# Listed edges' fields: broadcast matmuls on TensorE replaced by a store to memory and broadcast loads

## Chip, core and metric

One core of one Trainium2 chip runs one program. The metric is the time of one execution on the device in microseconds (us); "before" is the median of three timed runs. All engine times below are from one further execution, taken with the hardware profiler.

## What is computed

A graph attention layer, a residual and a layer norm over x (4096 x 512), with a 0/1 matrix `adj` (4096 x 4096, ones on the diagonal, other ones with chance 0.000488) and a list of 10000 edges, whose attention scores count only where `adj` has a one. Cut to what matters:

```python
q = (x[sub] @ Wq.T + bq).reshape(-1, 8, 64)
k = (x[obj] @ Wk.T + bk).reshape(-1, 8, 64)
att = ((q * k).sum(-1) / np.sqrt(64)).T
scores = zeros((8, 4096, 4096)).at[:, sub, obj].set(att)
scores = where(adj == 0, -inf, scores);  scores[:, i, i] = 1e-07
attn = softmax(scores, axis=2)
x = layernorm(x + (attn.sum(axis=0) / 8) @ x)
```

So nearly every row is a mean over its neighbours with equal weights. Only the rows that are the source of a listed edge that exists (a "live" edge) need real scores; they are corrected afterwards.

## The kernel before

**The dense part.** x is split into two float16 halves, `x_hi` and `x_lo`. The 4096 output rows go in 8 groups (0 to 7) of four blocks of 128. Groups 0 and 1 run interleaved; groups 2 to 7 run one after another in `multiply_group` on TensorE (PE), each in 8 chunks `c` of adj: per chunk 4 blocks x 4 tiles x 2 halves, 32 matmuls of 512 columns (L1285, L1286), adding in PSUM banks `ps_g`. VectorE (DVE) compares each chunk of adj with one (`find_edges`, L578) and counts neighbours (L591, L595); ScalarE (ACT) scales the result to `sel` (L1086), PE's weights. After a group ACT and DVE turn the banks into finished rows. SyncE (SP) loads the chunks, four buffers deep.

**The edge part** works on tiles of 128 live edges, one edge per lane; the loops over `tiles` take the number of tiles from the data, and the trace shows each loop body once. Its steps are written by hand between chunks: each engine runs its own list in order, and semaphores tie the lists together.

- Group 4: `edge_list` makes the list of live edges: `src` (source row), `key`, `edge_sb`. GpSimd (POOL) then gathers both ends' rows of x (L419, L407).
- Group 5, after chunk 4 on PE: `edge_products` (L1321, L1326) multiplies them with Wq and Wk; DVE's `edge_scores` (L729 to L738) makes the eight scores `att`.
- Group 6 on DVE, after chunk 1: `edge_maxima`. Eleven fields per edge (8 scores, source, key, running number) go to `field_out` (L754 to L759). PE's `edge_spread` (L1312), which stands after chunk 6 of group 5, multiplies each field, broadcast over 128 columns, with an identity matrix, so that every lane gets all 128 edges' values: the scores in `ps_a`, the other three in `ps_b`, copied to `spread_sb` (L761). DVE then compares all pairs (L764 to L782) and takes the highest score of each source row. ACT makes exponentials (L1139 to L1141).
- Group 6 on DVE, after chunk 3: `edge_sums` adds the exponentials of edges with one source (L828 to L832) by a matmul (L1350) that PE has after chunk 2. It needs the sources in all lanes again: `offer_sources` (L807) hands a column to PE, `spread_sources` (L1312) spreads it, `take_sources` (L812) copies it back. The loops offer and spread one column ahead, so with one tile each place spreads twice.
- Group 7: `coefficients` waits for the counts of PE's chunk 4 (L490 to L501). `edge_weights` looks up two numbers per source row: `mark_lane` (L838 to L842) makes a one-hot matrix `hot`, PE turns it (`turn_home`, L1356), `take_home` (L856) copies it to `look`, and PE's `edge_lookup` (L1363), after block 1 of chunk 4, multiplies with it. `edge_parts` (pairs again, L908; matmul L1373 after block 1 of chunk 5) corrects the rows; POOL scatters them (L450, L457), ACT loads the last group's rows back (L1192), and DVE mixes them with PE's last banks (L530).

## Time and profile before

| | |
|---|---|
| median of three runs | 474.92 us (474.28 to 476.53) |
| profiled execution, its time | 475.47 us |
| its span, first to last instruction | 473.7 us |
| mean granted TensorE clock | 0.996 |
| PE busy | 462.7 us, 98% of the span |
| DVE / ACT / POOL busy | 309.2 / 243.8 / 136.0 us |
| DMA | 107.35 MB, mean 227 GB/s |

The busy share says which engine is full; the chain that ended last says whose work the end followed; the waits say who was held up and by whom; the timeline gives start, duration and, in brackets, the idle time ahead of an instruction and its releaser. The profiled execution took 0.55 us more than the median, and 1.8 us lie outside its span.

### The profile page before, as it was taken

The page shows a single profiled execution, that of the slowest core. Times are in us where ns is not written, and L with a number is a line of the kernel's source. Part 1 is how long each engine was busy: PE and PEld are TensorE (multiplying, and loading weights), DVE is VectorE, ACT ScalarE, POOL GpSimd, SP SyncE. Part 2 cuts the span into 40 slices and gives each one's busy share as a digit, 9 for nine tenths or more (in the row PEclk, how much of TensorE's full clock was granted, in tenths as well). Part 3 has the DMA queues.
Part 4 walks back from the last instruction along what each step waited for, and adds up shares of the span by engine and source line. Part 5 has one row for each costly group of instructions (what it writes and reads, how often), then busy time and mean ns, then how long its engine had stood idle before and what let it go on. Part 6 is the DMA issues. An engine that isn't in the chain of part 4 may idle for free.

```text
span 473.7 us, 6223 instructions
## 1 busy us (share of the span) xinstructions
PE 462.7 (98%) x2234; PEld 212.8 (45%) x2234; DVE 309.2 (65%) x553; ACT 243.8 (51%) x389; POOL 136.0 (29%) x114
## 2 busy tenths in 40 slices
PE   8999999999999999999999999999999999999993
PEld 3444444444444444444454444444454444444441
DVE  6889999952946824857588337841569570785536
ACT  2453777724693942862328437840428580765302
POOL 1003888888888876000020000000002000010012
PEclk9999999999999999999999999999999999999998
DMA  8979999573593993882239966960408691771445
GB/s 282 346 244 419 354 352 322 189 251 97 145 360 120 348 344 109 279 343 89 90 104 335 385 250 264 352 263 1 172 15 258 234 388 44 256 245 57 91 112 155
DMA packets 32721, 107.35 MB, mean 227 GB/s; under 512 B 4850, under 2 KB 4975, under 8 KB 24754
## 3 DMA queue, kind: packets, MB, share of 16 engines
q1 hardware_dynamic: 20338, 86.87, 49.8%
q10 hardware_dynamic: 8912, 17.57, 10.3%
q0 software_dynamic: 3440, 2.51, 4.0%
q8 instruction: 18, 0.29, 0.2%
q14 instruction: 13, 0.11, 0.1%
HBM read 90.05 MB, written 17.30 MB: 227 GB/s over the span
## 4 chain that ended last, share of the span: by engine, by line
PE 84%; DVE 6%; DMA 4%; issue 2%; SPq 1%; ACT 1%; DVEq 0%
PE ps_g L1285 33%; PE ps_g L1286 33%; PE ps_g L1206 6%; DMA adj_raw<-adj_t 4%; PE ps_a L1206 3%; PE ps_a L1326 2%; PE ps_b L1206 1%; PE ps_cnt L1206 1%; DVE x_lo L610 1%; DVE ind L578 1%; SPq L340 1%; PE ps_g L1259 1%; PE ps_g L1258 1%; ACT sel L1086 1%; DVE y_row L514 1%
## 5 line engine op out<-in xcount | busy, mean ns | idle before, releaser
L1285 PE MATMUL ps_g<-x_hi,sel 128*128 128x512 f16 x768 | 291.0, 379 | 0.7 <-ACT sel L1086 0.7
L1286 PE MATMUL ps_g<-x_lo,sel 128*128 128x512 f16 x768 | 291.0, 379 | 0.0
L1086 ACT ACTIVATE sel<-ind,down 128x512 bf16<-128x512 bf16 x246 | 155.1, 708 | 101.7 <-DVE ind L578 78.7
L399 POOL DMA_INDIRECT adj_val_space<-adj_t,adj_index_space x80 | 119.7, 1497 | 64.5 <-DVE adj_index_space L644 40.4
L1285 PEld LDWEIGHTS ps_g<-x_hi,sel 128*128 128x128 bf16 x768 | 75.2, 98 | 90.5 <-ACT sel L1086 1.2
L1286 PEld LDWEIGHTS ps_g<-x_lo,sel 128*128 128x128 bf16 x768 | 75.1, 98 | 89.4 <-issue 0.7
L578 DVE TENSOR_SCALAR ind<-adj_raw 128x2048 bf16<-128x2048 f32 x62 | 77.0, 1244 | 19.1 <-ACT sel L1086 9.0
L595 DVE TENSOR_TENSOR count<-count,ind 128x2048 bf16<-128x2048 bf16 x50 | 61.2, 1225 | 1.6
L1065 ACT ACTIVATE x_hi<-x_space,up 128x512 f16<-128x512 f32 x32 | 20.8, 712 | 38.7 <-DVE up L628 38.7
L514 DVE SCALAR_TENSOR_TENSOR y_row<-g_row,w_off,x_row 128x512 f32<-128x512 f32 x28 | 20.7, 740 | 23.8 <-ACT x_row L1134 13.7
L426 POOL COPY ends<-edge_sb 128x2 int32<-128x2 int32 x1 | 0.2, 182 | 106.1 <-DVE row_top L790 106.1
L1206 PE MATMUL ps_g<-x_lo,sel 128*128 128x512 f16 x112 | 28.7, 379 | 0.0
L1206 PE MATMUL ps_g<-x_hi,sel 128*128 128x512 f16 x112 | 26.0, 379 | 1.6 <-ACT sel L1086 1.4
L1124 ACT ACTIVATE g_row<-ps_g 128x512 f32<-128x512 f32 x24 | 13.6, 590 | 23.3 <-PE ps_g L1286 22.9
L1134 ACT ACTIVATE x_row<-x_row,w_self 128x512 f32<-128x512 f32 x32 | 20.4, 710 | 8.8 <-DVE w_self L501 5.9
L490 DVE COPY nd_row<-diag 128x4 f32<-128x4 f32 x8 | 1.8, 227 | 35.4 <-PE ps_cnt L1273 35.4
L1103 ACT ACTIVATE y_row<-y_row,shift,rstd 128x512 f32<-128x512 f32 x31 | 22.7, 800 | 1.8 <-DVE shift L556 1.8
L610 DVE SCALAR_TENSOR_TENSOR x_lo<-x_space,up,x_hi 128x512 f16<-128x512 f32 x32 | 22.1, 747 | 0.0
L617 DVE TENSOR_REDUCE row_max<-x_space 128x4 f32<-128x2048 f32 (+1 forms) x11 | 18.7, 1700 | 3.4 <-DMA x_space<-x 3.4
L1109 ACT ACTIVATE std<-sq_sum,eps_col 128x4 f32<-128x4 f32 (+1 forms) x9 | 2.7, 297 | 34.5 <-DVE sq_sum L547 34.5
L517 DVE BATCH_NORM_STATS2 stats<-y_row 128x6 f32<-128x512 f32 x28 | 19.4, 694 | 1.0
L407 POOL DMA_INDIRECT x_space<-g_table,g_ends x2 | 1.9, 946 | 59.1 <-DMA g_table<-g_row 58.8
(254 smaller groups left out, 319.7 us busy)
## 6 DMA issues: line engine op xcount, KB each, us to landing
adj_raw<-adj_t SPq DMA_DIRECT2D x62, 1024.0 KB, 7.2
x_row<-x SPq DMA_DIRECT2D x8, 1024.0 KB, 5.5
x_space<-x SPq DMA_DIRECT2D x7, 1024.0 KB, 14.0
g_table<-g_row ACTq DMA_DIRECT2D x7, 1024.0 KB, 4.7
out<-y_row ACTq DMA_DIRECT2D x7, 1024.0 KB, 10.9
adj_raw<-adj_t SPq DMA_DIRECT2D x8, 256.0 KB, 5.2
adj_val_space<-adj_t,adj_index_space POOLq DMA_INDIRECT x80, 5.3
row_table<-x_row ACTq DMA_DIRECT2D x1, 1026.0 KB, 7.9
```

What stands on the lines that cost most here:

```text
L399: pool.indirect_dma_start(out=adj_val[:, c:c + 1], out_offset=None, in_=adj_flat, in_offset=bass.IndirectOffsetOnAxis(ap=adj_index[:, c:c ...
L514: nc.vector.scalar_tensor_tensor(y_row[:, k], g_row[:, k], w_off[:, n:n + 1], x_row[:, k, 0:H], ALU.mult, ALU.add).then_inc(y_made, 1)
L578: nc.vector.tensor_scalar(ind[:, s % IND_BUFS], adj_raw[:, b], 1.0, None, ALU.is_equal).then_inc(ind_made, 1)
L595: nc.vector.tensor_tensor(total, total, ind[:, s % IND_BUFS], ALU.add).then_inc(ind_added, 1)
L610: nc.vector.scalar_tensor_tensor(x_lo[:, n], x_raw[:, n // TC % X_BUFS, n % TC], up[:, n:n + 1], x_hi[:, n], ALU.mult, ALU.subtract).then_ ...
L1065: nc.scalar.activation(x_hi[:, n], x_raw[:, n // TC % X_BUFS, n % TC], ACT.Copy, scale=up[:, n:n + 1]).then_inc(hi_made, 1)
L1086: nc.scalar.activation(sel[:, s % SEL_BUFS, t], ind[:, s % IND_BUFS, t], ACT.Copy, scale=down[:, n:n + 1]).then_inc(sel_made, 1)
L1103: nc.scalar.activation(y_row[:, k], y_row[:, k], ACT.Identity, bias=shift[:, k:k + 1], scale=rstd[:, k:k + 1]).then_inc(out_made, 1)
L1134: nc.scalar.activation(x_row[:, k, 0:H], x_row[:, k, 0:H], ACT.Copy, scale=w_self[:, n:n + 1]).then_inc(xpart_made, 1)
L1206: last = nc.tensor.matmul(banks[g][k], sel[:, b, t, k * P:(k + 1) * P], x_part[:, n], start=start, stop=False)
L1285: nc.tensor.matmul(ps_g[k][:], w, x_hi[:, n], start=(n == 0), stop=False)
L1286: last = nc.tensor.matmul(ps_g[k][:], w, x_lo[:, n], start=False, stop=(n == NT - 1))
```

## The change

The eleven fields of a tile are put into `field_out` at the end of `edge_scores`, as soon as the scores are there. POOL stores them to a table in memory, `field_table`, and the sources also to `src_table`. It then loads the tile's fields back with a broadcast, so that each of the 128 lanes gets all 128 x 11 values in `fields` (720,896 bytes written). `edge_maxima` reads them there, each field with a step of 11 values, in place of PSUM and `spread_sb`. The two later spreads become loads of one row of `src_table` to all lanes: `src_row` for `edge_sums` and again for `edge_parts`, `look_row` for the lookup. The lookup matrix is made in `mark_home` from `look_row` by a comparison with the lane's number, with no transpose. PE loses `edge_spread`, `spread_sources` and `turn_home`; nothing is added there. POOL's list gains two stores and four loads. The diff, cut to its core (semaphores and renamed scratch tiles left out):

```diff
-        spread_sb = pair_space[:, (HEADS + 1) * P:(HEADS + 4) * P]
+        src_row, look_row = (pair_space[:, (HEADS + i) * P:(HEADS + i + 1) * P] for i in (1, 2))
+        fields = x_space[:, 0].rearrange("p t h -> p (t h)")[:, 0:P * (HEADS + 3)].rearrange("p (e f) -> p e f", f=HEADS + 3)
         same, younger, apart, pair_out = (pair_space[:, (HEADS + i) * P:(HEADS + i + 1) * P] for i in (4, 5, 6, 7))
-        hot, look = younger, apart
+        look_lane, look = younger.bitcast(I32), apart
...
-            pool.sem_inc(att_made, 1)
+            pool.sem_inc(field_room, 1)
+            pool.sem_inc(row_room, 1)
+            pool.sem_inc(look_room, 1)
...
-                pool.wait_ge(att_made, a + 1)
...
-                pool.drain()
+
+                pool.wait_ge(fields_made, a + 1)
+                pool.sem_inc(fields_seen, 1)
+                pool.dma_start(field_table[bass.ds(a, 1)].rearrange("o p f -> p (o f)"), field_out[:]).then_inc(field_sent, 16)
+                pool.dma_start(src_table[bass.ds(a, 1)].rearrange("o p -> p o"),
+                               field_out[:, HEADS:HEADS + 1]).then_inc(field_sent, 16)
+
+                pool.wait_ge(field_sent, 32 * a + 32)
+                pool.sem_inc(fields_seen, 1)
+
+            def spread_row(dst, a):
+                return pool.dma_start(dst, src_table[bass.ds(a, 1)].rearrange("o p -> (o p)").partition_broadcast(P))
+
+            with pool.Fori(0, tiles) as b:
+
+                pool.wait_ge(field_room, b + 1)
+                pool.sem_inc(fields_seen, 1)
+                pool.dma_start(fields.rearrange("p e f -> p (e f)"),
+                               field_table[bass.ds(b, 1)].rearrange("o p f -> (o p f)").partition_broadcast(P)).then_inc(spread, 16)
+            with pool.Fori(0, tiles) as a:
+
+                pool.wait_ge(row_room, a + 1)
+                pool.sem_inc(fields_seen, 1)
+                spread_row(src_row, a).then_inc(row_in, 16)
...
+                pool.wait_ge(look_room, a + 1)
+                pool.sem_inc(fields_seen, 1)
+                spread_row(look_row, a).then_inc(look_in, 16)
+
+            pool.wait_ge(sums_made, 1)
+            with pool.Fori(0, tiles) as a:
+                spread_row(src_row, a).then_inc(part_row_in, 16)
...
-                                        ALU.mult, ALU.mult).then_inc(att_made, 1)
+                                        ALU.mult, ALU.mult)
+                dve.drain()
+                nc.vector.tensor_copy(field[:, 0:HEADS], heads(att, a))
+                nc.vector.tensor_copy(field[:, HEADS:HEADS + 1], one(src, a))
+                nc.vector.tensor_copy(field[:, HEADS + 1:HEADS + 2], one(key, a))
+                nc.vector.tensor_copy(field[:, HEADS + 2:HEADS + 3], one(seq, a))
+                dve.drain()
+                nc.vector.tensor_copy(field_out[:], field[:]).then_inc(fields_made, 1)
...
-                nc.vector.tensor_copy(field[:, 0:HEADS], heads(att, b))
-                nc.vector.tensor_copy(field[:, HEADS:HEADS + 1], one(src, b))
-                nc.vector.tensor_copy(field[:, HEADS + 1:HEADS + 2], one(key, b))
-                nc.vector.tensor_copy(field[:, HEADS + 2:HEADS + 3], one(seq, b))
-                dve.drain()
-                nc.vector.tensor_copy(field_out[:], field[:]).then_inc(fields_made, 1)
-                dve.wait_ge(spread, b + 1)
-                nc.vector.tensor_copy(spread_sb, ps_b[:, 0:3 * P])
-                dve.drain()
+                dve.wait_ge(spread, 16 * b + 16)
+                dve.sem_inc(row_seen, 1)
                 with dve.Fori(0, tiles) as a:
-                    nc.vector.tensor_scalar(same, spread_sb[:, 0:P], one(src, a), None, ALU.is_equal)
-                    nc.vector.tensor_scalar(younger, spread_sb[:, 2 * P:3 * P], one(seq, a), None, ALU.is_lt)
+                    nc.vector.tensor_scalar(same, fields[:, :, HEADS], one(src, a), None, ALU.is_equal)
+                    nc.vector.tensor_scalar(younger, fields[:, :, HEADS + 2], one(seq, a), None, ALU.is_lt)
...
-                    for i in range(2):
-                        nc.vector.tensor_tensor(pair_att[:, 4 * i:4 * i + 4], ps_a[:, i].rearrange("p (h e) -> p h e", e=P),
-                                                apart.unsqueeze(1).to_broadcast([P, 4, P]), ALU.add)
+                    nc.vector.tensor_tensor(pair_att[:, 0:HEADS], fields[:, :, 0:HEADS].rearrange("p e h -> p h e"),
+                                            apart.unsqueeze(1).to_broadcast([P, HEADS, P]), ALU.add)
...
-        def offer_sources(dve, a, offered):
-
-            nc.vector.tensor_copy(field_out[:, 0:1], one(src_wide, a)).then_inc(offered, 1)
-
-        def take_sources(dve, a, spread):
-
-            dve.wait_ge(spread, a + 1)
-            nc.vector.tensor_copy(spread_sb[:, 0:P], ps_b[:, 0:P])
-            dve.drain()
...
-            take_sources(dve, 0, row_spread)
...
-                offer_sources(dve, a + 1, row_field)
+                dve.wait_ge(row_in, 16 * a + 16)
+                dve.sem_inc(row_seen, 1)
...
-                take_sources(dve, a + 1, row_spread)
-
-        def mark_lane(dve, a):
-
-            nc.vector.tensor_scalar(home_i[:, 0:1], edge_sb[:, bass.ds(a, 1), 0], P - 1, None, ALU.bitwise_and)
-            dve.drain()
-            nc.vector.tensor_copy(home[:, 0:1], home_i[:, 0:1])
-            dve.drain()
-            nc.vector.tensor_scalar(hot, lane[:], home[:, 0:1], None, ALU.is_equal).then_inc(hot_made, 1)
-
-        def mark_block(dve, a):
-
-            nc.vector.tensor_scalar(home_i[:, 1:2], edge_sb[:, bass.ds(a, 1), 0], P.bit_length() - 1, None,
+                dve.sem_inc(row_room, 1)
+            dve.sem_inc(sums_made, 1)
+
+        def mark_home(dve, a):
+
+            dve.wait_ge(look_in, 16 * a + 16)
+            nc.vector.tensor_copy(look_lane, look_row)
+            nc.vector.tensor_scalar(block_i[:], edge_sb[:, bass.ds(a, 1), 0], P.bit_length() - 1, None,
                                     ALU.logical_shift_right)
             dve.drain()
-            nc.vector.tensor_copy(home[:, 1:2], home_i[:, 1:2])
-            dve.drain()
-            nc.vector.tensor_scalar(block_mark, lane[:, 0:NT], home[:, 1:2], None, ALU.is_equal)
-
-        def take_home(dve, a):
-
-            dve.wait_ge(hot_turned, a + 1)
-            nc.vector.tensor_copy(look, ps_a[:, 1, 0:P]).then_inc(look_made, 1)
+            nc.vector.tensor_scalar(look_lane, look_lane, P - 1, None, ALU.bitwise_and)
+            nc.vector.tensor_copy(block_f[:], block_i[:])
+            dve.drain()
+            nc.vector.tensor_scalar(look, look_lane, seq[:, 0:1], None, ALU.is_equal).then_inc(look_made, 1)
+            nc.vector.tensor_scalar(block_mark, lane[:, 0:NT], block_f[:], None, ALU.is_equal)
+            dve.drain()
...
-                mark_lane(dve, a + 1)
-                mark_block(dve, a)
-                dve.drain()
+                mark_home(dve, a)
...
-            take_sources(dve, 0, src_spread)
...
-                offer_sources(dve, a + 1, src_field)
+                dve.wait_ge(part_row_in, 16 * a + 16)
...
-            group(SCORE_GROUP + 1, {1: lambda: edge_maxima(dve, tiles),
-                                    2: lambda: offer_sources(dve, 0, row_field), 3: lambda: edge_sums(dve, tiles)})
-            group(GR - 1, {1: lambda: mark_lane(dve, 0)})
-            take_home(dve, 0)
-            offer_sources(dve, 0, src_field)
+            group(SCORE_GROUP + 1, {1: lambda: edge_maxima(dve, tiles), 3: lambda: edge_sums(dve, tiles)})
+            group(GR - 1)
...
-            def edge_spread():
-
-                with pe.Fori(0, tiles) as b:
-                    pe.wait_ge(fields_made, b + 1)
-                    for h in range(HEADS):
-                        spread_field(h, ps_a[:, h // 4, (h % 4) * P:(h % 4 + 1) * P])
-                    for i in range(3):
-                        last = spread_field(HEADS + i, ps_b[:, i * P:(i + 1) * P])
-                    last.then_inc(spread, 1)
-
-            def spread_sources(a, offered, spread):
-
-                pe.wait_ge(offered, a + 1)
-                spread_field(0, ps_b[:, 0:P]).then_inc(spread, 1)
...
-                    spread_sources(a + 1, row_field, row_spread)
...
-            def turn_home(a):
-
-                pe.wait_ge(hot_made, a + 1)
-                nc.tensor.transpose(ps_a[:, 1, 0:P], hot, ident[:]).then_inc(hot_turned, 1)
...
-                    turn_home(a + 1)
...
-                    spread_sources(a + 1, src_field, src_spread)
...
-            multiply_group(pe, SCORE_GROUP, between={CH // 2: edge_products, CH - 2: edge_spread})
-            multiply_group(pe, SCORE_GROUP + 1, between={1: lambda: spread_sources(0, row_field, row_spread),
-                                                         2: edge_sums}, count_at=CH - 1)
-            multiply_group(pe, GR - 1, between={2: lambda: turn_home(0), 3: lambda: spread_sources(0, src_field, src_spread)},
-                           between_banks={(CH // 2, 1): edge_lookup, (CH // 2 + 1, 1): edge_parts}, count_at=CH // 2)
+            multiply_group(pe, SCORE_GROUP, between={CH // 2: edge_products})
+            multiply_group(pe, SCORE_GROUP + 1, between={2: edge_sums}, count_at=CH - 1)
+            multiply_group(pe, GR - 1, between_banks={(CH // 2, 1): edge_lookup, (CH // 2 + 1, 1): edge_parts}, count_at=CH // 2)
...
+               "field_table": ((edge_columns(pairs.shape[0]), P, HEADS + 3), F32),
+               "src_table": ((edge_columns(pairs.shape[0]), P), F32)}
```

How the lists change where it matters. DVE, end of `edge_scores` and start of `edge_maxima`, before (the dots stand for chunks 0 and 1 of group 6; row_sum holds `att`, x_space holds `spread_sb`):

```order
L738 ISA
L738 TENSOR_SCALAR row_sum<-tile_top,valid 128x8
L727 REGISTER_ALU
L727 COMPARE_AND_BRANCH
...
L753 UNCONDITIONAL_BRANCH
L753 ISA
L754 COPY field<-row_sum 128x8
L755 COPY field<-src_wide 128x1
L756 COPY field<-key 128x1
L757 COPY field<-seq 128x1
L759 COPY field_out<-field 128x11
L761 COPY x_space<-ps_b 128x384
```

and now (x_space holds `fields`; line numbers are those of the changed file):

```order
L774 TENSOR_SCALAR row_sum<-tile_top,valid 128x8
L778 COPY field<-row_sum 128x8
L779 COPY field<-src_wide 128x1
L780 COPY field<-key 128x1
L781 COPY field<-seq 128x1
L783 COPY field_out<-field 128x11
L763 REGISTER_ALU
L763 COMPARE_AND_BRANCH
...
L796 UNCONDITIONAL_BRANCH
L799 UNCONDITIONAL_BRANCH
L800 TENSOR_SCALAR x_space<-x_space,src_wide 128x128
L801 TENSOR_SCALAR x_space<-x_space,seq 128x128
```

The copies into `field_out` moved ahead of chunk 0 of group 6; the copy out of `ps_b` is gone, and a wait for the load stands ahead of the pairs.

PE, group 6 between chunk 2 and chunk 3 (ps_b holds the spread sources, then the sums), before:

```order
L1285 MATMUL ps_g<-x_hi,sel 128x512
L1286 MATMUL ps_g<-x_lo,sel 128x512
L1346 UNCONDITIONAL_BRANCH
L1346 ISA
L1312 MATMUL ps_b<-ident,field_out 128x128
L1348 UNCONDITIONAL_BRANCH
L1348 ISA
L1350 MATMUL ps_b<-p_field,x_space 128x9
L1348 REGISTER_ALU
```

and now:

```order
L1298 MATMUL ps_g<-x_hi,sel 128x512
L1299 MATMUL ps_g<-x_lo,sel 128x512
L1339 UNCONDITIONAL_BRANCH
L1340 UNCONDITIONAL_BRANCH
L1340 ISA
L1342 MATMUL ps_b<-p_field,x_space 128x9
L1340 REGISTER_ALU
L1340 COMPARE_AND_BRANCH
```

The spread ahead of the sum's matmul is gone; the matmul stands at the same place.

POOL, from the gather of the edges' ends to the gather of `g_table`, before:

```order
L419 COPY ends<-edge_sb 128x2
L407 DMA x_space<-x,ends 128x512 x2
L416 REGISTER_ALU
L416 COMPARE_AND_BRANCH
L426 COPY ends<-edge_sb 128x2
L427 COPY g_ends<-digits_space 128x1
L407 DMA x_space<-x,ends 128x512 x2
L407 DMA x_space<-g_table,g_ends 128x512
```

and now (waits, branches and register instructions left out between the rows):

```order
L424 COPY ends<-edge_sb 128x2
L413 DMA x_space<-x,ends 128x512 x2
L431 DMA field_table<-field_out 128x11
L432 DMA src_table<-field_out 128x1
L441 UNCONDITIONAL_BRANCH
L445 DMA x_space<-field_table 128x1408
L447 UNCONDITIONAL_BRANCH
L439 DMA x_space<-src_table 128x128
L454 COPY ends<-edge_sb 128x2
L455 COPY g_ends<-digits_space 128x1
L413 DMA x_space<-x,ends 128x512 x2
L413 DMA x_space<-g_table,g_ends 128x512
```

Between the two gathers POOL now has two stores, the load of `fields` and the load of `src_row`; the load of `look_row` follows the gather of `g_table`.

## Rows read from the trace of the kernel before

**Rows 1.** Page: busy time of each engine; the chain that ended last.
```profile
PE 462.7 (98%) x2234; PEld 212.8 (45%) x2234; DVE 309.2 (65%) x553; ACT 243.8 (51%) x389; POOL 136.0 (29%) x114
...
PE 84%; DVE 6%; DMA 4%; issue 2%; SPq 1%; ACT 1%; DVEq 0%
```
**Rows 2.** Waits of PE, groups 2 to 7: us in total, times, longest us.
```profile
PE ps_g L1285 <- ACT sel L1086: 0.7, 1, 0.7
```
**Rows 3.** Chain that ended last, in order of time: start us, us, what.
```profile
321.92 0.45 PE ps_a L1321 x4
...
344.09 1.78 PE ps_a L1312 x16
345.88 0.67 PE ps_b L1312 x6
...
367.27 0.22 PE ps_b L1312 x2
```
**Rows 4.** Timeline of PE: start us, us, line, operation, count.
```profile
374.45 0.29 PE L1350 MATMUL ps_b<-p_field,x_space 128*128 128x9 f32 x2
...
440.74 0.33 PE L1363 MATMUL ps_b<-nd_row,x_space 128*128 128x64 f32 x2
```
**Rows 5.** Timeline of DVE from the scores to the first pair.
```profile
332.65 0.23 DVE L738 TENSOR_SCALAR row_sum<-tile_top,valid 128x8 f32 x1 [0.21 <-issue]
333.07 1.23 DVE L578 TENSOR_SCALAR ind<-adj_raw 128x2048 bf16<-128x2048 f32 x1 [0.19 <-issue]
...
341.22 0.17 DVE L759 COPY field_out<-field 128x11 f32<-128x11 f32 x1
346.59 0.56 DVE L761 COPY x_space<-ps_b 128x384 f32<-128x384 f32 x1 [5.20 <-PE ps_b L1312]
347.40 0.29 DVE L764 TENSOR_SCALAR x_space<-x_space,src_wide 128x128 f32<-128x128 f32 x1 [0.26 <-issue]
```
**Rows 6.** Timeline of POOL and DVE: instructions beside each other, and a gather's issue.
```profile
241.33 1.23 DVE L595 TENSOR_TENSOR count<-count,ind 128x2048 bf16<-128x2048 bf16 x1
...
241.39 1.21 POOL L419 COPY ends<-edge_sb 128x2 int32 x1 [54.77 <-issue]
...
355.49 1.03 POOL L407 DMA_INDIRECT x_space<-x,ends  x1 [0.79 <-issue]
```
**Rows 7.** DMA issues: count, KB each, median us from issue to landing.
```profile
g_table<-g_row ACTq DMA_DIRECT2D x7, 1024.0 KB, 4.7
...
x_space<-bq SPq DMA_DIRECT2D x1, 256.0 KB, 14.2
...
x_space<-x,ends POOLq DMA_INDIRECT x5, 5.1
...
row_table<-x_space,late_index POOLq DMA_INDIRECT x1, 3.2
```
**Rows 8.** Timeline of DVE: the pairs' widest step, small steps, the sums.
```profile
348.76 1.29 DVE L775 TENSOR_TENSOR x_space<-ps_a,x_space 128x512 f32<-128x512 f32 x2
...
355.43 0.24 DVE L795 TENSOR_TENSOR place_space<-rep,live_sum_space 128x80 f32<-128x80 f32 x1
...
368.20 0.24 DVE L818 COPY p_edge<-once 128x80 f32<-128x80 f32 x1
...
369.20 0.29 DVE L812 COPY x_space<-ps_b 128x128 f32<-128x128 f32 x1
...
370.43 0.17 DVE L830 COPY p_field<-p_edge 128x9 f32 x1 [0.18 <-issue]
```
**Rows 9.** Windows: stretch, then busy us of PE, PEld, DVE, ACT, POOL; clock, DMA.
```profile
347.40:370.60 23.20, 23.20 (x111) 10.72 (x109) 20.96 (x52) 16.08 (x24) 2.71 (x4) 1.00 0.60 200
```
**Rows 10.** Timeline of ACT: `sel` of chunk 3, group 6.
```profile
366.77 2.56 ACT L1086 ACTIVATE sel<-ind,down 128x512 bf16<-128x512 bf16 x4 [0.90 <-DVE ind L578]
```
**Rows 11.** Timeline of DVE: the last coefficient of group 7; the first mix.
```profile
438.55 0.16 DVE L501 SCALAR_TENSOR_TENSOR w_self<-inv_z,w_d 128x4 f32<-128x4 f32 x1
...
461.30 0.75 DVE L530 SCALAR_TENSOR_TENSOR y_row<-ps_g,x_row 128x512 f32<-128x512 f32 x1 [5.66 <-PE ps_g L1286]
```

More of the change, by code:

```diff
@@ L41, in edge_columns, with build @@
     return n
-def build(nc, x, adj_t, adj_diag, pairs, wq_t, bq, wk_t, bk, out, g_table, row_table):
+def build(nc, x, adj_t, adj_diag, pairs, wq_t, bq, wk_t, bk, out, g_table, row_table, field_table, src_table):
     N, H = x.shape
@@ L262, in build @@
         digits_out = sem("digits_out")
-        row_field = sem("row_field")
-        row_spread = sem("row_spread")
+        field_sent = sem("field_sent")
+        fields_seen = sem("fields_seen")
+        row_seen = sem("row_seen")
+        row_in = sem("row_in")
+        row_room = sem("row_room")
+        sums_made = sem("sums_made")
+        look_in = sem("look_in")
+        look_room = sem("look_room")
+        part_row_in = sem("part_row_in")
         sum_ready = sem("sum_ready")
@@ L821, in edge_sums @@
             dve.drain()
-            take_sources(dve, 0, row_spread)
             with dve.Fori(0, tiles) as a:
-                offer_sources(dve, a + 1, row_field)
+                dve.wait_ge(row_in, 16 * a + 16)
+                dve.sem_inc(row_seen, 1)
                 with dve.Fori(0, tiles) as b:
                     n = a * tiles + b
-                    nc.vector.tensor_scalar(pair_out, spread_sb[:, 0:P], one(src, b), None, ALU.is_equal)
+                    nc.vector.tensor_scalar(pair_out, src_row, one(src, b), None, ALU.is_equal)
                     dve.drain()
@@ L907, in edge_parts @@
                     n = a * tiles + b
-                    nc.vector.tensor_scalar(pair_out, spread_sb[:, 0:P], one(src, b), None, ALU.is_equal)
+                    nc.vector.tensor_scalar(pair_out, src_row, one(src, b), None, ALU.is_equal)
                     dve.wait_ge(obj_in, 16 * (n + a) + 16)
@@ L1308, in edge_list @@
                     last.then_inc(digits_out, 1)
-            def spread_field(column, dst):
-                return nc.tensor.matmul(dst, field_out[:, column:column + 1].to_broadcast([P, P]), ident[:],
-                                        start=True, stop=True)
             def edge_products():
```

18 lines of the change are left out of this document (7 added, 11 removed).

## The prediction

> **What bounds the kernel now.** I read the page first: PE is busy for 98% of the span and makes up 84% of the chain that ended last [rows 1]. A busy PE need not be a PE without slack, so next come its waits: from group 2 on it was held up once, for 0.7 us [rows 2], in group 4 by the timeline, which the change leaves alone. In groups 5 to 7, where the change works, PE never waits. The chain in order of time then shows what PE does there besides the dense matmuls: the eleven spreads are on the chain with 1.78 and 0.67 us, and a spread of the sources with 0.22 [rows 3]; there are four of these (chunks 1 and 2 of group 6, chunk 3 and block 1 of chunk 5 of group 7), all of one size. So each us of PE work taken out there is a us of the span, as long as nobody comes late in its place. DVE is where that can happen: in group 6 it waited 5.20 us for the spread [rows 5], and from there to the sums it is busy for 20.96 of 23.20 us, the rest being small gaps of its own [rows 9]. DVE's lateness at the pairs arrives undiminished at the sums.
>
> **What PE loses.** Eleven spreads: 1.78 + 0.67 = 2.45 us. Four spreads of sources: 4 x 0.22 = 0.88. Two transposes of the one-hot matrix: a transpose of the same size costs 0.45 / 4 = 0.11 us [rows 3], so 0.22. Sum 3.55 us, with nothing added on PE. The granted clock is 1.00, its upper level of 2.4 GHz, in the stretch that changes most [rows 9], and PE stays as busy there.
>
> **What takes the spread's place: store, load, then pairs.** Times are those of the profiled execution. The scores are made at 332.65 + 0.23 = 332.9 [rows 5]. Five small copies follow now (the last takes 0.17); I estimate 0.6 for all, so the fields are ready at 333.5. POOL must wake and set up the issue: ahead of a gather it took 0.79 us for that and 1.03 us for the issue itself [rows 6]. The first store's issue starts at 334.3. But DVE's comparison of chunk 0 (1.23 us) now runs from about 333.7 to 334.9, and [rows 6] show a POOL copy that began with a DVE instruction and ended with it, after 1.21 us. So POOL is held until 334.9 at worst. The second store's issue starts 1.03 us later, at 335.3 to 335.9. A store from POOL landed 3.2 us after its issue, a gather 5.1 [rows 7]: landed at 338.5 to 341.0. With 0.8 us for the next issue, the load of the fields starts at 339.3 to 341.8.
>
> No row shows this load: 720,896 bytes from POOL's queue, one row to all lanes. The nearest by queue and pieces is the gather (5.1 us), by size the 1 MB store of ACT (4.7); farther off is the load of a bias row to all lanes, 14.2 us for 256 KB [rows 7], but that one was issued behind two loads of 1 MB on its own queue. I take 5.1, on the late start: landed at 346.9; the early end is 339.3 + 4.7 = 344.0, the far end 341.8 + 14.2 = 356.0. DVE starts the pairs some 0.3 us after (0.26 in [rows 5]), at 347.2. Before they started at 347.40. So DVE is at the same place as before; coming earlier would gain nothing, for it is not the bound.
>
> The Trainium skill ("DMA: Bandwidth & Descriptors", section on the anatomy of a DMA from GpSimd's path) gives about 2.0 us plus the bytes at 436 GB/s per DMA. By that my estimate for the load is 3.7 us, and the pairs would start near 345.8; the forecast would stay as it is.
>
> **The pairs themselves.** The widest step took 1.29 us in two halves from PSUM [rows 8]; now it is one instruction over 1024 values that lie 11 values apart in SBUF. Every other reading of the fields has the same step. [rows 8] have a copy of 80 values that writes with a step of 9 values in 0.24 us, just as long as an instruction over 80 neighbouring values; so I take no loss. The trace has no reading with such a step; a doubling of the widest step, 1.3 us, is the upper end, and half a step saved the lower.
>
> The Trainium skill ("SBUF — State Buffer", section on the port swizzle) speaks against the change here: SBUF lines are 16 bytes, and each access that goes on to a new line pays a penalty, so only a step of up to 4 float32 is free. A step of 11 would pay on every value; by that rule my estimate is the upper end, and DVE reaches the sums 1.1 us later than before. The row above shows no such penalty, though for writing only.
>
> **How much lateness DVE can afford.** PE gets to the sums' matmul, before at 374.45 [rows 4], earlier by the eleven spreads and two of the sources: 374.45 - 2.45 - 0.44 = 371.56. DVE hands the sums' operand over at 370.43 + 0.17 = 370.60 [rows 8], and its way there has lost a copy from PSUM (0.29) and two offers: 370.3 at most. PE is 1.3 us behind it. The next thing due is `sel` of chunk 3, ready at 366.77 + 2.56 = 369.33 [rows 10], and PE comes for it at 374.45 + 0.15 - 2.89 = 371.7: 2.4 us behind. So DVE may be 1.3 us late for nothing; beyond, each us costs a us. With the value taken (0.2 early) the wait is 0, with the doubled step on top (1.1 late) still 0.
>
> **The other loads and the lookup.** The loads of `src_row` are issued right behind the fields' load and, for `edge_parts`, behind `look_row`, long before DVE asks for them; POOL has nothing queued behind its new waits that is due sooner (its next task waits for DVE after the pairs anyway). These cost nothing. In group 7 the lookup matrix was ready before the counts; now it is made between the last coefficient (438.55 + 0.16 = 438.71, [rows 11]) and PE's lookup at 440.74 [rows 4], a gap of 2.0 us that both ends keep, since both start from the counts. In it fall three steps over 128 values (0.29 each, [rows 5]) and two drains: I estimate 1.3 us. At nothing, then; twice that would make PE wait 0.6. Behind the lookup DVE has fewer copies than before and reaches the pairs no later. The end follows PE: DVE had waited 5.66 us for PE's bank when it began the last rows [rows 11], and both the correction and PE's banks move up together.
>
> **Sum.** 475.47 - 3.55 = 471.9 us for the profiled execution, which lies 0.55 above the median of the runs. Against the median: 474.92 - 3.55 = 471.4 us.
>
> **Rivals.** (1) The load takes the spread's place as the late one. For: two trips through memory in a row against one handover, POOL can be held by DVE, and only 1.3 us of slack. Against: POOL's own transfers landed after 3.2 and 5.1 us [rows 7]. With a landing midway to the far end, 9.6 us, the pairs start at 351.7, 4.3 late, PE waits 3.0 at the sums: 474.4. (2) The far row is the true one, a row read by all lanes is slow: landing 14.2 us after issue at 341.8, pairs at 356.3, 8.9 late, a wait of 7.6: 474.92 - 3.55 + 7.6 = 479.0, slower than before. PE begins to wait when the load lands 347.4 - 0.3 + 1.3 - 341.8 = 6.6 us after its issue, and the gain of 3.55 is used up at 10.1 us; from there on it is a loss. Against it: the 2 MB ahead of that row in its queue explain most of its time, and POOL's queue has nothing of the kind ahead. (3) The matmuls go, but PE's time does not: `sel` or banks come just in time and PE waits instead. That would leave 474.9. Against it: 2.4 us of slack at the tightest chunk, and no wait of PE in groups 5 to 7.
>
> **Chances.** Forecast 0.68, rival 1 0.19, rival 2 0.07, rival 3 0.06. A measurement of this kernel tells a change of about 0.5%, 2.4 us, from none. Faster: the forecast with a wait below 1.2 us, 0.68. Same: rivals 1 and 3, 0.25. Slower: rival 2, 0.07. The forecast's own range is 470.6 (the runs' lowest lies 0.64 under the median) to 472.5; up to 474.6 it takes in most of rival 1 and leaves out rivals 2 and 3 and little else.
>
> **What would show it.** In the profile of the changed kernel: no spreads or transposes on PE in groups 6 and 7 and no new wait of PE at L1350's successor (the sums); the first pair of DVE near 347; the load of the fields landing in about 5 us; the widest step of the pairs at 1.2 to 1.3 us and not 2.5; PE's lookup without a wait. The forecast fails if PE waits for DVE at the sums by more than a us, or if the load lands more than 7 us after its issue.

## The result: slower by 0.6%, and the profile after

| | before | after |
|---|---|---|
| median of 7 runs (us) | 474.92 (474.15 to 476.53) | 477.54 (477.19 to 479.39) |
| ratio after / before | | 1.0061, 95% interval 1.0047 to 1.0075 |
| profiled execution: time, span (us) | 475.47, 473.7 | 477.47, 475.9 |
| TensorE's new waits in group 6 (us) | 0 | 5.4 |

Predicted were 471.4 us and 470.6 to 474.6: wrong, with the sign wrong too. TensorE lost what was to be lost: 2234 - 2202 = 32 matmul records [rows 1], two for each of 11 + 4 spreads and one for each of two transposes. But waits for VectorE and for a DMA took their place in the chain that ended last (PE 84%, DVE 6%, DMA 4% in [rows 1]). The page of the changed kernel, busy time of TensorE and the chain's shares:

```profile
PE 459.6 (97%) x2202; PEld 208.7 (44%) x2202; DVE 306.9 (64%) x538; ACT 243.9 (51%) x389; POOL 138.4 (29%) x120
...
PE 74%; DVE 10%; DMA 8%; issue 3%; SPq 1%; ACT 1%; DVEq 1%; POOLq 0%; POOL 0%
```

What TensorE waits for, from 325 us on (us in total, times, longest); [rows 2] have neither line:

```profile
PE ps_g L1298 <- ACT sel L1099: 2.9, 1, 2.9
PE ps_b L1342 <- DVE p_field L856: 2.5, 1, 2.5
```

The waits of 5.4 us eat the 3.55 that the matmuls gave, and leave a loss of 1.9; the two profiled executions are 2.0 apart. Where the lateness comes from is read from the chain of waits from the fields to the sums (start us, us, what):

```profile
333.53 0.18 DVE field_out L783
333.95 0.59 issue
334.64 0.51 issue
335.24 10.40 DMA src_table<-field_out
346.21 0.57 issue
346.80 5.94 DMA x_space<-field_table
...
377.14 0.18 DVE p_field L856
377.37 0.39 PE ps_b L1342 x2
```

The longest piece is neither the fields' store nor their load, but the second store: 128 numbers, 512 bytes, 10.40 us. The DMA issues (KB each, median us from issue to landing) beside it; the prediction bounded all stores by [rows 7]:

```profile
x_space<-field_table POOLq DMA_DIRECT2D x1, 704.0 KB, 5.9
...
field_table<-field_out POOLq DMA_DIRECT2D x1, 5.5 KB, 2.2
src_table<-field_out POOLq DMA_DIRECT2D x1, 0.5 KB, 10.4
```

The store of eleven times as many bytes took a fifth of the time. VectorE's timeline (last bracket: idle time before, and what ended it) shows what becomes of it:

```profile
353.05 0.33 DVE L800 TENSOR_SCALAR x_space<-x_space,src_wide 128x128 f32<-128x128 f32 x1 [12.14 <-DMA x_space<-field_table]
...
354.59 1.98 DVE L810 TENSOR_TENSOR x_space<-x_space 128x1024 f32<-128x1024 f32 x1
```

The first pair starts at 353.05 (347.40 in [rows 5]), and the widest step takes 1.98 us for 1.29 [rows 8]. The sums' operand is ready at 377.14 + 0.17 = 377.31, 6.7 us later than before.

### The profile page after: what moved, and what is told of

It reads as the page before. It is cut to its first block, busy times and chain, and to the rows that moved or that the text cites. A ratio compares the mean times of both kernels' runs of the same rounds, so it can differ in the third digit from the quotient of the medians.

```text
span 475.9 us, 6175 instructions
## 1 busy us (share of the span) xinstructions
PE 459.6 (97%) x2202; PEld 208.7 (44%) x2202; DVE 306.9 (64%) x538; ACT 243.9 (51%) x389; POOL 138.4 (29%) x120
## 4 chain that ended last, share of the span: by engine, by line
PE 74%; DVE 10%; DMA 8%; issue 3%; SPq 1%; ACT 1%; DVEq 1%; POOLq 0%; POOL 0%
PE ps_g L1298 29%; PE ps_g L1299 29%; PE ps_g L1219 6%; DMA adj_raw<-adj_t 4%; PE ps_a L1219 3%; DMA src_table<-field_out 2%; PE ps_a L1334 2%; PE ps_b L1219 1%; PE ps_cnt L1219 1%; DVE ind L614 1%; DVE y_row L550 1%; DMA x_space<-field_table 1%; DVE x_lo L646 1%; SPq L344 1%; DVE count L631 1%
## 5 line engine op out<-in xcount | busy, mean ns | idle before, releaser
L1298 PEld LDWEIGHTS ps_g<-x_hi,sel 128*128 128x128 bf16 x768 | 75.2, 98 | 94.2 <-ACT sel L1099 4.6
L1219 PEld LDWEIGHTS ps_g<-x_hi,sel 128*128 128x128 bf16 x112 | 10.6, 97 | 15.5 <-ACT x_hi L1078 3.5
```

The source lines that it names most:

```text
L1219: last = nc.tensor.matmul(banks[g][k], sel[:, b, t, k * P:(k + 1) * P], x_part[:, n], start=start, stop=False)
L1298: nc.tensor.matmul(ps_g[k][:], w, x_hi[:, n], start=(n == 0), stop=False)
```

## The experiments

**Theory A**: the loss is GpSimd's wait for the landing of the second store, whose pieces are of 4 bytes. **Theory B**: it is that store too, but by holding the DMA engines, so that the load lands late whoever waits for it. **Rival C**: the round trip through memory and the reading at a step of 44 bytes cost it, whatever the second store does. The edits are shortened to their core; semaphores, indices and waits that follow from them are left out. Medians are set beside runs of the kernel before on the same chip.

**Only the source rows wait for the second store.** The store stays where it is, with a semaphore of its own.

```diff
-  pool.dma_start(src_table[a], field_out[:, HEADS:HEADS+1]).then_inc(field_sent, 16)
-  pool.wait_ge(field_sent, 32 * a + 32)
+  pool.dma_start(src_table[a], field_out[:, HEADS:HEADS+1]).then_inc(src_sent, 16)
+  pool.wait_ge(field_sent, 16 * a + 16)
...  # ahead of the loads of src_row
+  pool.wait_ge(src_sent, 16 * a + 16)
```

> The changed kernel with one thing undone: the load of the fields waits for the store of the fields alone (landing 2.2 us after its issue at 334.57 us, so about 336.8); the store of the sources' numbers, in pieces of 4 bytes, stays where it is, right behind it on the same queue, and only the loads of the source rows wait for it. Theory A (the cost is the wait for the second store's landing): the load is issued near 337.4 and lands 5.9 us later, the pairs start at 343.4 instead of 353.05, the operand of the sums comes at 367.7 instead of 377.31, TensorE waits for neither sel nor the sums beyond the 0.7 us of before, and the time is 477.54 less the new wait of 5.4 = 472.1, down to 471.4 by the sum of the prediction. Theory B (the 4-byte pieces hold the DMA engines until 345.6, so that a load behind them lands late whoever waits for it): the load lands between 346 and 351.5 us, the sums' operand at 370.3 to 375.8, and the time is 472 to 476. Rival C (the round trip through memory and the reading of the fields at a step of 44 bytes are what costs, not the second store): 476 or more.

Measured: 472.70 us (472.07 to 476.57, four of the twelve executions above 474), 0.9968 of before (0.9947 to 0.9988). GpSimd's timeline:

```profile
334.67 0.57 POOL L434 DMA_DIRECT2D src_table<-field_out  x1
337.32 0.54 POOL L447 DMA_DIRECT2D x_space<-field_table  x1 [2.08 <-issue]
```

and the landings of these two:

```profile
x_space<-field_table POOLq DMA_DIRECT2D x1, 704.0 KB, 10.0
...
src_table<-field_out POOLq DMA_DIRECT2D x1, 0.5 KB, 10.6
```

The load is issued 9.5 us earlier, as A says, but takes 10.0 us instead of 5.9, as B says: it lands at 337.32 + 10.05 = 347.4, some 2 us behind the pieces (334.67 + 10.6 = 345.3). TensorE's only wait from 325 us on:

```profile
PE ps_b L1348 <- DVE p_field L862: 0.8, 1, 0.8
```

C is out as the bulk of the loss: memory trip and step are all there, and the time is 4.8 us lower. A is right on the wait, B on what is left of it. Why four executions took longer is not shown; the one profiled took 472.15.

**The second store moved behind the load.**

```diff
-  pool.dma_start(src_table[a], field_out[:, HEADS:HEADS+1])...      # between store and load of the fields
+  pool.wait_ge(spread, 16 * tiles)                                  # the fields' load has landed
+  nc.gpsimd.tensor_copy(src_col[:], src[:, bass.ds(a, 1)])
+  pool.dma_start(src_table[a], src_col[:]).then_inc(src_sent, 16)
```

> The store of the sources is taken out of the stretch between the score and the pairs: GpSimd copies the sources and stores them only when the load of the fields has landed, waits for that store, and then loads the source rows. Theories A and B alike: the fields' load is issued near 337.4, lands by 343.4, the pairs start there, the sums' operand comes at about 367.7 (before 370.60), TensorE has the 0.7 us at sel and nothing at the sums, and the time is 471.4 to 472.1; the store of the sources still takes some 10 us (from about 345 to 355.5), its row lands by 362 and nobody waits for it. Rival C (memory round trip and strided reading cost what was lost): 476 or more. Rival D (the 4-byte pieces were slow only because they ran beside the store of the fields): the sources' store takes 2 to 4 us here, the time is 471.4 all the same.

Measured: 471.36 us (471.03 to 472.44), 0.9920 of before (0.9902 to 0.9939): the prediction's 471.4. GpSimd's timeline:

```profile
337.90 0.56 POOL L446 DMA_DIRECT2D x_space<-field_table  x1 [2.67 <-issue]
```

and the landings:

```profile
x_space<-field_table POOLq DMA_DIRECT2D x1, 704.0 KB, 4.0
...
src_table<-src_col POOLq DMA_DIRECT2D x1, 0.5 KB, 6.7
```

With no 4-byte piece ahead of it the same load lands in 4.0 us (10.0 above; 4.0 to 5.9 in all five versions that store the sources behind it). The first pair starts at 342.21, TensorE waits for nothing from 325 us to the end, and the full 3.55 us are there: 475.04 - 471.36 = 3.7 beside the runs of before on the same chip. Rival D falls as the whole cause: the store takes 6.7 us, not 2 to 4, without a store of the fields beside it. This version beats both kernels.

**Lateness without any 4-byte piece.** To the version above one or three more stores of the fields, each waited for, ahead of the load:

```diff
   pool.wait_ge(field_sent, 16 * a + 16)
+  pool.dma_start(dose_table[i], field_out[:]).then_inc(dose_sent, 16)
+  pool.wait_ge(dose_sent, 16 * i + 16)                             # i = 0, or i = 0, 1, 2
```

> The kernel with the later store of the sources, and one more store of the fields (5.5 KB in pieces of 44 bytes, to a place that nobody reads), issued and waited for between the fields' store and their load: lateness without any 4-byte piece ahead of the load. It costs some 3.3 us (2.2 to land and 1.1 to wait and issue). Theory A (only the time at which the sums' operand is ready counts): the operand comes at 366.19 + 3.3 = 369.5, TensorE is there at about 371.6, so nothing waits and the time is that of the kernel without the extra store, 471.4. If the round trips or the store itself cost TensorE something: 472.5 or more.

Measured: 472.23 us (471.23 to 472.55), 0.9933 of before (0.9915 to 0.9951), which can't be told from the 0.9920 without the store. The store took 3.1 us, the load behind it 5.9 instead of 4.0, so the operand came at 372.10 + 0.17 = 372.3 rather than at 369.5. TensorE's only wait from 325 us on is for it:

```profile
PE ps_b L1354 <- DVE p_field L868: 0.2, 1, 0.2
```

So some 5.5 us of lateness (this profile begins 0.35 later) cost almost nothing.

> As the run with one extra store, but three, one after the other, each waited for: some 9.9 us of lateness and no 4-byte piece ahead of the load. Theory A: the operand of the sums comes at 366.19 + 9.9 = 376.1, TensorE, there at 371.6, waits 4.5 us in all, part of it already at sel as in the changed kernel, and the time is 471.4 + 4.5 = 475.9 (475 to 476.5 by how long the stores take). If the 4-byte pieces harmed the changed kernel otherwise than by making the load late (by holding the DMA engines from other transfers): 473 to 474.5, the rest of the loss being missing here.

Measured: 477.35 us (476.59 to 478.17), 1.0044 of before (1.0030 to 1.0058). With 44-byte stores alone the loss of the changed kernel is back, so it is the time at which the operand is ready that counts. It is 1.4 us more than the 475.9 worked out, though the waits are as expected, 2.1 + 2.5:

```profile
PE ps_b L1358 <- DVE p_field L872: 2.5, 1, 2.5
PE ps_g L1314 <- ACT sel L1115: 2.1, 1, 2.1
```

The rest stands in the windows around the end of the second wait, at 376.2 (stretch, its length, busy us of PE, PEld, DVE, ACT, POOL; granted clock, DMA share, GB/s):

```profile
376.00:377.00 1.00, 0.80 (x3) 0.53 (x4) 0.29 (x2) 1.00 (x2) 0.00 (x0) 0.67 0.82 344
377.00:379.00 2.00, 2.00 (x6) 0.75 (x5) 1.28 (x3) 1.03 (x3) 0.00 (x0) 0.50 0.06 24
379.00:380.00 1.00, 1.00 (x4) 0.40 (x3) 1.00 (x1) 1.00 (x2) 0.00 (x0) 0.62 0.98 381
380.00:382.00 2.00, 2.00 (x11) 0.88 (x10) 1.97 (x3) 2.00 (x4) 0.00 (x0) 1.00 1.01 288
```

For about 0.66 + 2 + 0.76 = 3.4 us the granted clock was 0.50, the lower level of 1.2 GHz: 6 matmuls in 2 us for 11. (A stretch that shows 0.67 was at 0.50 for two thirds of its time.) That is 1.7 us lost on top of the wait: 471.33 + 4.6 + 1.7 = 477.6, beside 477.82 for this profiled execution.

**The price of small stores.** Stores added to the later-store version, each waited for; first beside the kernel's loads, then (the first of these again) in its quiet last part.

> The kernel with the later store of the sources, and with nine stores added for their price alone, each waited for before the next: seven on GpSimd's queue ahead of the gather of the table's rows (where GpSimd has nothing to do between 361 and 418 us), two on SyncE's at the end. a: 128 lanes, 4 bytes each, into one stretch of 512 bytes. b: the same lanes, each piece 64 bytes from the last. c: each piece 4096 bytes from the last. d: 128 lanes, 44 bytes each, side by side. e: 64 bytes each. f: one lane, 44 bytes. g: one lane, 512 bytes. h and i on SyncE's queue: as a and as d. If 4-byte pieces are slow whatever their place: a, b, c and h take 8 to 11 us, d, e, f, g and i 2 to 2.5 us. If pieces are slow only where several share a stretch of memory: a and h 8 to 11 us, c 2 to 3 us, b in between or like c. If the store is slow only beside another one: all nine take 2 to 3 us. Total time beside the point; 471.4 to 475 for the work before the end, plus what SyncE's two add.

> The kernel with the later store of the sources, and six stores for their price on SyncE's queue in the last 45 us, when little else is transferred, each waited for: a: 128 lanes, 4 bytes each, side by side (512 bytes). b: the pieces 16 bytes apart. c: 64 bytes apart. d: 4096 bytes apart. e: 44 bytes a lane, side by side. f: 8 bytes a lane, side by side. If small pieces are slow because many of them meet in one stretch of 512 bytes: a 7 us as in the run with nine stores, b between (32 pieces in a stretch, 2.5 to 4 us), c, d, e 1.6 to 2.3 us, f about half of a's excess over 1.6 (4 to 5 us). If the size of the piece alone decides: a, b, c and d 7 us, f less, e 1.6.

The landings in the quiet part (a: 4 bytes a lane, side by side; b, c, d: 16, 64 and 4096 bytes apart; e: 44 bytes side by side; f: 8 bytes side by side):

```profile
probe_a<-field_out SPq DMA_DIRECT2D x1, 0.5 KB, 7.3
probe_b<-field_out SPq DMA_DIRECT2D x1, 0.5 KB, 1.4
probe_c<-field_out SPq DMA_DIRECT2D x1, 0.5 KB, 1.4
probe_d<-field_out SPq DMA_DIRECT2D x1, 0.5 KB, 1.4
probe_e<-field_out SPq DMA_DIRECT2D x1, 5.5 KB, 2.0
probe_f<-field_out SPq DMA_DIRECT2D x1, 1.0 KB, 9.7
```

Neither case of the second expectation holds. The size of the piece alone is not it (a and b have the same), and neither is the number of pieces in a stretch (b has 32 in 512 bytes and is as fast as d with one in 4096). Pieces of the same size and number cost 7.3 us side by side and 1.4 with 16 bytes from one to the next. f ran partly beside other loads (a DMA share of 1.07 from 440 to 443 us), so its 9.7 is no clean price. The share of the DMA engines' time over a (425.5 to 433.2 us in 40 slices of 0.19 us, in tenths) and its packets:

```profile
DMA  0000012000000000000000000000000000000000
...
DMA packets 144, 0.00 MB, mean 0 GB/s; under 512 B 144, under 2 KB 144, under 8 KB 144
```

All 144 packets are through by 426.9 us; the landing came at 425.75 + 7.3 = 433.05. For six of the seven us nothing is recorded as moving: the DMA engines are not busy with the pieces, it is the completion that is late. The later store of the version above, on the queue that the kernel uses (GpSimd's), shows the same (343.3 to 350.1 us in slices of 0.17 us; issued at 343.34, landed 6.7 us later):

```profile
DMA  7846304211110000000000000000090000000000
```

There the store is 32 packets, and the last of them ends by 345.6; up to the landing at 350.0 only one packet of instructions moves. The Trainium skill ("DMA: Bandwidth & Descriptors", Latency and other measured facts) lays most of a transfer's fixed cost of about 2 us to the receipt's way back from the target; the idle stretch here would fit that at three times the length, but no run shows what fills it, or why the placing decides.

In the run with nine stores, five met other loads or their end: 4 bytes side by side took 11.3 us, 64 bytes apart 4.5, 4096 bytes apart 5.2, 44 bytes a lane 5.9, 64 bytes a lane 2.6. The rest had the engines to themselves: one lane's 44 or 512 bytes 1.6, and on SyncE's queue 4 bytes side by side 7.0, 44 bytes 1.6. So 3.1 to 4.3 us of a price among other loads belong to these (11.3 against 7.0, 4.5 and 5.2 against 1.4, 5.9 against 1.6), and the side-by-side store has its 6 us on top.

**The same 4-byte pieces, 16 bytes apart, in the changed kernel's own place.**

```diff
-  src_table: (tiles, P);     src_table[a] <- field_out[:, HEADS:HEADS+1]
+  src_table: (tiles, P, 4);  src_table[a][:, 0] <- field_out[:, HEADS:HEADS+1]
```

> The changed kernel with its order of stores and its wait for both, and with one thing other: the sources' store puts its 128 pieces of 4 bytes 16 bytes apart (a row of 2 KB instead of 512 bytes), as in the store that took 1.4 us in the quiet run. The row is blanked by a store of its own while GpSimd waits for the scores, the source rows are loaded with their gaps (256 KB a load instead of 64) and read at a step of 16 bytes. Theory A, with the side-by-side placing as the cause: the second store lands in 1.4 to 2.5 us instead of 10.4, the fields' load is issued by 338.3, lands by 344.2, the sums' operand comes at 368.5 or before, TensorE does not wait for it, and the time is 471.4 (up to 472). If 4-byte pieces are slow in this stretch wherever they lie (beside the loads of the adjacency): the store takes 7 us or more, and the time is 475 to 477.5.

Measured: 472.58 us (471.91 to 473.36), 0.9948 of before (0.9935 to 0.9961). The placing alone turns the loss into a gain. The store's landing:

```profile
src_table<-field_out POOLq DMA_DIRECT2D x1, 0.5 KB, 6.1
```

and TensorE's only wait from 325 us on:

```profile
PE ps_b L1352 <- DVE p_field L866: 1.3, 1, 1.3
```

But the store took 6.1 us and not 1.4, so the load started 4 us later than expected and TensorE waits 1.3 us. The store is issued within 0.1 us of SyncE's two loads of the adjacency (1 MB each, issued from 334.63 on, the store at 334.71); the extra stores of 44-byte pieces in that stretch took 3.0 and 3.1 in the median. By these differences, each of two landings in different profiles, the 10.4 us are about 4.3 of side-by-side placing (10.4 - 6.1), 4.7 of those loads' company (6.1 - 1.4), and 1.4 of the store itself.

The packets of the two stores bear this out. They begin to move 4.2 us after the issue in the changed kernel (339.4) and 4.3 here (339.0); in between the DMA engines are busy at about 0.95, and from the end of the fields' store on with the adjacency alone. The last one ends 5.3 us after the issue in both (340.5 and 340.0). From there to the landing it is 5.1 us in the changed kernel and 0.8 here: so the placing costs its 4.3 us after the last packet. The windows of the changed kernel before the packets and from the last of them to the landing (columns as above):

```profile
336.00:339.30 3.30, 3.30 (x21) 1.56 (x19) 1.91 (x8) 1.72 (x3) 0.00 (x0) 1.00 0.96 271
340.50:345.60 5.10, 5.10 (x25) 2.35 (x24) 0.41 (x1) 1.74 (x3) 0.00 (x0) 1.00 1.29 58
```

While the side-by-side store is on its way to its landing, the rest of the adjacency moves at 58 GB/s instead of 271, with the engines shown as busy; those two loads landed after 8.5 us in the median, 5.8 in this run. This is what theory B says, and it fits the slow load of the first experiment, whose packets trail on until 345.7, where the pieces landed at 345.3.

**The source rows alone.** TensorE spreads the eleven fields as before, and only the source rows go through memory (this also leaves the fields' store, load and strided reading out).

```diff
+  edge_spread and the copy of its result kept as before
-  store and load of the fields
```

> One part of the change alone: the eleven fields are spread by TensorE as in the kernel before, and only the source rows (for the sums, the lookup, the parts) go through memory, stored by GpSimd as soon as the scores are made. TensorE loses four spreads of 0.22 and two transposes of 0.11 us, 1.1 in all, and the pairs start about where they did (347.4). Theory A, with the wait for the 4-byte store as the whole loss: nobody waits for the source row before 370 us, so the time is 474.92 - 1.1 = 473.8. If the 4-byte store or the lookup from rows cost something of their own: 474.9 or more.

Measured: 474.25 us, 0.9981 of before (0.9969 to 0.9994), 0.9 us less than the runs of before beside it (475.12): the 1.1 of the four spreads and two transposes, near enough. The store took 8.7 us here and cost nothing: it landed at 343.0, and VectorE first reads its row at 369.8. It was issued at 334.34, beside the same two loads of the adjacency (from 334.48 on) but with no store of the fields ahead of it. Its packets began to move 3.0 us after the issue and ended by 338.1, and 4.9 us later it landed.

**The step of 44 bytes.** The same 5632 bytes are read as eleven runs of 128.

```diff
-  fields = ....rearrange("p (e f) -> p e f", f=HEADS + 3)
+  fields = ....rearrange("p (f e) -> p e f", f=HEADS + 3)
```

> The changed kernel with its late store, but the pair steps read the fields at a step of 4 bytes instead of 44: the same 5632 bytes a lane are taken as 11 runs of 128 values, so the fields are mixed up, the scores mean nothing, and the exponentials are kept finite by comparing instead of subtracting. If the step of 44 bytes is what made the widest pair step take 1.98 us for the 1.29 of before: it takes 1.2 to 1.3 us, the compares 0.2 us less in all, the sums' operand comes at 376.4 instead of 377.31, and, since TensorE waits for it, the time falls by the same 0.9 us, to 476.6. If the strided reading is free and the step was slow for another reason (a transfer at the same time, the lock between VectorE and GpSimd): 1.98 us again and 477.5.

> The changed kernel itself, beside the run below, for comparison on one chip: 477.5; the operand of the sums ready near 377.3, TensorE's waits 2.9 at sel and 2.5 at the sums. If TensorE's granted clock falls to 0.5 for some us behind these waits in part of the executions, as in the profiles of the run with three stores and of the one that read the fields in line (376 to 380 us), those take about 1.5 to 2 us longer: half of 3.3 to 4 us.

> The pair steps read the fields at a step of 4 bytes once more (the fields are mixed up, the scores mean nothing), beside the changed kernel on the same chip: if the step of 44 bytes is worth the 0.75 us that the widest step and the 0.2 us that the compares and the key step took less, and if nothing but TensorE's clock kept the first try from showing it, the fastest and the middle executions here lie 0.9 us below the changed kernel's. If it is worth nothing on the path: the same time.

VectorE's timeline of the first of these runs in line, the widest step:

```profile
354.96 1.23 DVE L810 TENSOR_TENSOR x_space<-x_space 128x1024 f32<-128x1024 f32 x1
```

1.23 us against 1.98: the step of 44 bytes costs 0.75 us there, and some 0.2 in the smaller ones. The times do not show it clearly: 477.64 in line against 477.54, then 477.46 against 478.08 for the changed kernel on one chip, where 0.9 was expected. The fastest executions on that chip are 1.0 apart (476.11 and 477.10), as expected; the middle ones are not. Two things as large lie over it: the store's landing (10.4 to 11.9 us over these four profiles) and TensorE's clock. The first profile in line had the clock at 0.50 from 376.7 to 380.1, the second, with the same waits of 2.1 and 2.5 us, kept 1.00, and they took 478.35 and 476.19 us. The changed kernel, run again, shows the clock's part at its largest (TensorE's timeline, then the windows with columns as above):

```profile
369.52 0.61 PE L1298 MATMUL ps_g<-x_hi,sel 128*128 128x512 f16 x1 [4.10 <-ACT sel L1099]
369.92 0.64 PE L1299 MATMUL ps_g<-x_lo,sel 128*128 128x512 f16 x1
...
374.56 0.38 PE L1298 MATMUL ps_g<-x_hi,sel 128*128 128x512 f16 x1
```
```profile
367.00:369.00 2.00, 0.00 (x0) 0.00 (x0) 1.97 (x3) 2.00 (x4) 0.72 (x1) 0.67 0.80 195
369.00:372.00 3.00, 2.48 (x6) 0.89 (x7) 2.93 (x5) 1.75 (x2) 0.00 (x0) 0.50 0.86 360
```

One wait of 4.1 us, in which the clock fell, and behind it twelve matmuls 0.42 us apart instead of 0.216: 369.52 to 374.56 is 5.0 us for 2.6. TensorE's slowness then hides the wait at the sums. This execution took 479.18 us, the quickest of the same kernel beside it 477.10.

## Point by point: why the prediction was wrong

**TensorE's 3.55 us: right.** The later-store version, with all these matmuls gone and no new wait, measures 3.7 below before; the source rows alone give 0.9 of it. (The reading that TensorE "never waits" in groups 5 to 7 of the kernel before misses 0.2 us at `edge_products`, L1326, which the change leaves alone.)

**The fields ready at 333.5, the first issue at 334.3 to 334.9: right** (333.53 and 334.57).

**The second store's landing: the step that failed.** It was taken as 3.2 to 5.1 us by two rows of GpSimd's queue [rows 7] that carry whole rows of x, and took 10.4. The prediction counted the store as one more issue and never asked for its pieces: 128 numbers, one from each lane, put side by side. The runs show that this placing costs 4.3 us in its place and 5.9 in quiet, and that the adjacency's loads, issued at the same moment, hold its packets back by some 4 us more. The load was so issued at 346.80, 5.0 us behind the forecast's late end of 341.8; with 0.8 more in the load itself the pairs came at 353.05, 5.85 behind the forecast of 347.2. The Trainium skill ("DMA: Bandwidth & Descriptors", Specifications) says that transfers below 512 bytes are done by read-modify-write. The size alone is not what these runs show: 4-byte pieces took 1.4 us when 16 bytes apart and 44-byte pieces 2.0 us side by side.

**The rival had the right mechanism in the wrong place.** "The load takes the spread's place as the late one" named the trip through memory, but gave the lateness to the load; it landed in 5.9 us, near the 5.1 taken, and in 4.0 in the later-store version.

**The step of 44 bytes: mis-sized.** It was taken at nothing, by a row that writes with such a step. Reading costs 0.75 us in the widest instruction, and with the smaller ones 0.9; the bound of 1.3 held. From the first pair to the operand VectorE took 377.31 - 353.05 = 24.3 us, where the forecast had 22.9 (370.3 - 347.4): 0.9 of the 1.4 is the step, and 0.4 a longer gap ahead of L817 (0.56 us for 0.18). The rule of the Trainium skill ("SBUF — State Buffer", port swizzle) on 16-byte lines, which the prediction quoted against itself, has the sign right: reading 44 bytes apart took 1.6 times as long, not the twice that the prediction estimated by it.

**The slack of 1.3 us: right.** It was counted from 370.3 to TensorE's arrival at 371.56. In the later-store version, where nothing waits, the sums' matmul starts at 371.57. In the changed kernel it starts at 377.37, 5.8 us later, where the operand's 377.31 - 371.56 gives 5.75; the profile counts 2.9 + 2.5 = 5.4 of it as waits. The 2.9 came at `sel`, not at the sums, a chunk earlier than the slack was looked at, but the sum is the same, since TensorE that has waited at `sel` waits less at the sums. The run with one extra store confirms the edge from the other side (some 5.5 us late against the later-store version, 0.2 us of wait).

**The clock: taken at 1.00 throughout, and not always there.** The sum for the changed kernel is 475.47 - 3.55 + 5.4 = 477.3, and the profiled execution took 477.47 at a granted clock of 1.00 behind its waits of 2.9 and 2.5 us. In the other profile of that kernel it fell to 0.50, and the execution took 1.7 us more, part of it by a store that landed 1.5 us later. Why waits of the same length (2.1 and 2.5 us in both runs in line) bring the clock down in one execution and not in another stays open.

**The lookup from rows and the other loads: right.** TensorE does not wait there in any profile.

## What to carry to other kernels

Price a transfer by the pieces it writes and where they land, not by its bytes or its queue: one number from each lane put side by side was the dearest transfer on the path, and nothing in a profile without such a store warns of it. A wait should ask only for what its waiter reads, and what isn't due soon should be stored behind what is: moving one store turned 477.5 us into 471.4. Where TensorE comes to wait as it did here, for 2 to 4 us, the clock that may fall behind the wait belongs on the bill too.

## What the runs showed of the hardware that was not expected

- 128 pieces of 4 bytes stored side by side landed 7.0 to 7.3 us after their issue in a quiet stretch, 8.7 to 11.9 beside loads of 1 MB, and 6.7 to 8.2 as the later store; 16 bytes apart 1.4 in quiet and 6.1 in the changed kernel's place. In quiet the packets are through after about a us, and the landing comes six us later.
- From the last packet of such a store to its landing (5.1 us in the changed kernel) the 1 MB loads beside it moved at 58 GB/s, and at 271 before.
- A load of 704 KB issued behind such a store on the same queue, before it landed, took 10.0 us; with none on its way ahead 4.0 to 5.9.
- Reading float32 values 44 bytes apart took VectorE 1.98 us for 1024 values a lane, 1.23 when neighbouring.
- With waits of 2.1 and 2.5 us the granted clock of TensorE was 0.50 for 3.4 us in two profiles and stayed at 1.00 in a third; with 2.9 and 2.5 it stayed at 1.00, and with one of 4.1 it was 0.50 for 6.8 us.
